# Mixed attention: the lone maximum matmul behind a chunk's values is issued beside the one in front of them

## The chip, the cores and the metric

One core of a Trainium2 chip runs the whole kernel. The metric is the device time of one execution in microseconds (us), median over runs; the profile comes from one further execution.

## The reference, cut to what matters

A decoder layer on x of 8 x 512 x 256: latent self-attention with 16 heads of 64, then the stage that matters here, then a router with eight experts. The stage is a causal self-attention of 16 heads of 16 dimensions plus a cross-attention of the same heads over 1601 context rows, their sum multiplied by Wp:

```python
att = jnp.einsum('bhqd,bhkd->bhqk', q, k) * scale
att = jnp.where(causal[None, None], att, -jnp.inf)
y = jnp.einsum('bhqk,bhkd->bhqd', jax.nn.softmax(att, axis=-1), v)
attc = jnp.einsum('bhqd,bhkd->bhqk', qc, kc) * scale
y = y + jnp.einsum('bhqk,bhkd->bhqd', jax.nn.softmax(attc, axis=-1), vc)
```

Both softmaxes subtract the exact maximum of each query row, so the kernel computes the logits twice: once with queries on the partitions, to take the maximum, and once with keys on the partitions, for the exponentials.

## The kernel before, in words

The stage is `mixed_attention` (L1076 to L1491). It runs 32 steps, one for each batch and group of four heads (a quad). A step has 17 **chunks** of 128 keys: chunks 0 to 3 are the self keys (chunk c has queries from 128 c on, so 512, 384, 256 and 128 columns), chunks 4 to 16 the context keys. A quad's four heads lie as j = 0, 1 (a free axis) and a = 0, 1 (partitions 0 to 63 and 64 to 127, the two **halves** of the array). Operands are split in high and low parts, stacked to 48 rows, so one head's matmul fills one half (`half`, L1386).

For each chunk TensorE does:

- `scores` (L1443), once for j = 0 and once for j = 1: two matmuls, one in each half, with 49 rows (the 49th carries the negated maximum), into one of two buffers d_pS. In self chunks small mask matmuls follow. ScalarE turns each buffer into exponentials (L1372, two per chunk).
- `values` (L1460): the exponentials of the chunk before, times the values, in eight matmuls of 32 columns of weights and all 128 rows, into d_pY.
- **Jobs** of `make` (L1390): the row maxima of the step to come. A `cross` or `self` job is one matmul of up to 512 columns in one half; `both` is two narrow ones in one half; `tail` four of 66 columns in one half; `rise` is a matmul against a difference of keys, whose positive part ScalarE takes (L1365), and `leap` uses that positive part. `turn` transposes the maxima and `sums` transposes the values' result; both use the whole array.

Each job writes one slot of d_pM, a **ring of three** (RING, L1100). A job's weight load waits until the slot's last user, three jobs earlier, has been read. VectorE reads the jobs in their order, one after the other (`read`, L1287: L1304 for cross, L1284 for self and both, L1309 for leap, L1314 for tail); a rise is read by ScalarE. The wait is at the head of `make`:

```python
if number - RING in rises:
    pe.wait_ge(risen, rises[number - RING] + 1)
elif number >= RING:
    pe.wait_ge(job_read, reads[number - RING] + 1)
```

Where a job stands is written out by hand in three tables (L1132 to L1140). BEFORE gives every chunk two jobs between its two `scores`; BETWEEN gives one job in front of `values` in 15 chunks (all but 0 and 2); AFTER gives one job behind `values` in the same 15 chunks. Behind it come `turn` or `sums` in chunks 0, 2, 11 and 13. The text below calls the jobs of a chunk the **first** and **second** (BEFORE), the **between** and the **after** job. Where a chunk has all four, the after job's slot is that of the same chunk's first job, and the between job's slot that of the previous chunk's after job. The last step makes no jobs for a next one. The order in which VectorE reads is the order of the numbers, and the diff leaves it as it is, but for one exchange of two self jobs.

The other queues stand apart: SyncE loads operands two steps ahead and moves each transposed row of maxima into its operand (`row`, L1217), GpSimd forms the key differences and the final sum.

Of the kernel before, what the change touches and what calls it, by code (L numbers as in the profile page):

```python
# [1075 lines left out]
def mixed_attention(nc, g):  # L1076
# [5 lines left out]
    with ExitStack() as ctx:  # L1082
# [40 lines left out]
        def pair(*job):  # L1123

            return [job + (a,) for a in range(2)]

        def rising(t, j, a):
# [3 lines left out]
        plain = [job for t in range(TT) for n in range(NB) for job in pair("cross", n, t, 1)]  # L1131
# [3 lines left out]
        BETWEEN = {1: plain[12], 3: plain[13], 4: plain[14], 5: ("leap", 0, 0, 1), 6: ("leap", 0, 0, 0), 7: ("leap", 1, 0, 1), 8: plain[15],  # L1135
                   9: ("leap", 1, 0, 0), 10: plain[16], 11: ("leap", 2, 0, 1), 12: plain[17], 13: ("leap", 2, 0, 0), 14: ("leap", 3, 0, 1),
                   15: ("leap", 3, 0, 0), 16: plain[18]}
        AFTER = {1: plain[19], 3: plain[20], 4: plain[21], 5: ("both", 0, 0), 6: ("both", 0, 1), 7: ("self", 2, 0, 0), 8: ("self", 2, 0, 1),
                 9: ("self", 2, 1, 0), 10: ("self", 2, 1, 1), 11: plain[22], 12: ("tail", 0, 0), 13: ("tail", 0, 1), 14: ("tail", 1, 0),
                 15: plain[23], 16: ("tail", 1, 1)}  # L1140

        jobs, reads, rises = [], {}, {}
        before, between, after = {}, {}, {}
# [3 lines left out]
        def add(job, at):  # L1147

            number = len(jobs)
            jobs.append((job, at))  # L1150
            family = FAMILY.get(job[0], job[0])
            first.setdefault((family, at), number)
            if family == "rise":
                first.setdefault(("cross", at), number)
                rises[number] = len(rises)
            else:
                reads[number] = len(reads)
            last_of[family, at] = number
            return number
# [5 lines left out]
        for it in range(STEPS):  # L1165
            more = it + 1 < STEPS
            for c in range(CH):
                before[it, c] = [add(job, it + 1) for job in BEFORE[c] if more]
                between[it, c] = [add(BETWEEN[c], it + 1)] if more and c in BETWEEN else []
                after[it, c] = [add(AFTER[c], it + 1)] if more and c in AFTER else []  # L1170
                if c == CROSS_TURN:
# [179 lines left out]
        def _(act):  # L1351
# [6 lines left out]
            def positive_part(number):  # L1358

                x = rises[number]  # L1360
                act.wait_ge(job_done, number + 1)
                if x >= RISES:
                    (_, t, j, a), at = jobs[rise_jobs[x - RISES]]
                    act.wait_ge(job_read, reads[place[("leap", t, j, a), at]] + 1)
                nc.scalar.activation(rise[:, x % RISES, :], pM[:, number % RING, :], ACT.Relu).then_inc(risen, 1)  # L1365

            for it in range(STEPS):
                for c in range(CH):
                    _, _, lo, n = chunk(c)
                    for j in range(2):  # L1370
                        act.wait_ge(st_done, (it * CH + c) * 2 + j + 1)
                        nc.scalar.activation(prob[0:n, prob_slot(it, c), 2 * j:2 * j + 2, lo:S], pS[0:n, j, :, lo:S], ACT.Exp,  # L1372
                                             scale=HW ** -0.5).then_inc(exp_done, 1)
                        if j == 0:
                            for number in before[it, c]:
                                if number in rises:
                                    positive_part(number)
                    if c == 0 and it > 0:
                        copy_sums(it - 1, 1)
                    if c == TT:  # L1380
                        copy_sums(it, 0)
# [3 lines left out]
        def _(pe):  # L1385
# [57 lines left out]
            def scores(it, c, j):  # L1443
                cross, b, lo, n = chunk(c)
                k = it % K
                keys, qry = (kc, qc) if cross else (ks, qs)
                if b == 0 and j == 0:
                    pe.wait_ge((cross_row if cross else self_row)[k], (it // K + 1) * 32)
                at_least(pe, exp_done, (it * CH + c) * 2 + j - 1)
                for a in range(2):  # L1450
                    last = nc.tensor.matmul(pS[0:n, j, a, lo:S], keys[k][half(a, PARTS + 1), j, b * P:b * P + n],  # L1451
                                            qry[k][half(a, PARTS + 1), j, lo:S], start=True, stop=bool(cross))
                if not cross:
                    for s in range(2):
                        for a in range(2):
                            last = nc.tensor.matmul(pS[:, j, a, lo:lo + P], g["id_half"][half(a, 64), s, :],
                                                    g["mask_t_half"][half(a, 64), s, :], start=False, stop=s == 1)
                last.then_inc(st_done, 1)

            def values(it, c):  # L1460
                cross, j, lo, n = chunk(c)
                k = it % K
                if c == 0:
                    pe.wait_ge(in_v[k], (it // K + 1) * 32)
                if j == 0:
                    at_least(pe, y_ready, 2 * it + cross)
                pe.wait_ge(exp_done, (it * CH + c) * 2 + 2)
                for h in range(4):
                    last = nc.tensor.matmul(pY[32 * h:32 * h + 32, lo:S], v[k][0:n, c, 32 * h:32 * h + 32],  # L1469
                                            prob[0:n, prob_slot(it, c), h, lo:S], start=j == 0, stop=c in (TT - 1, CH - 1))  # L1470
                last.then_inc(pv_done, 1)
# [3 lines left out]
            for it in range(STEPS):  # L1475
                for c in range(CH):
                    scores(it, c, 0)
                    for number in before[it, c]:
                        make(number)
                    scores(it, c, 1)  # L1480
                    for number in between[it, c]:
                        make(number)
                    if c > 0:
                        values(it, c - 1)
                    elif it > 0:
                        values(it - 1, CH - 1)
                    for number in after[it, c]:
                        make(number)
            values(STEPS - 1, CH - 1)
            for number in closing:  # L1490
                make(number)  # L1491
# [514 lines left out]
def decoder_layer(nc, i):  # L2006
    with ExitStack() as ctx:
# [24 lines left out]
        with ExitStack() as early:  # L2032
# [16 lines left out]
            latent_attention(nc, g)  # L2049
            cross_stage(nc, g, i)  # L2050
        mixed_attention(nc, g)
        late = Resources(nc, ctx)
        g["wi"] = [late.sb(f"wi_{k}", [P, DC, FI], F32) for k in range(WEIGHT_SLOTS)]
# [29 lines left out]
```

## Time and profile before

| What | us |
|---|---|
| median of three runs | 3006.58 (3004.12 to 3011.78) |
| the profiled execution | 2998.63 |
| its span | 2996.9 |
| TensorE busy in the span | 2690.3 (90%) |
| VectorE busy | 2097.7 (70%) |
| ScalarE busy | 1581.1 (53%) |
| mixed attention, about | 1165 to 2607 |

Times of the profile count from the span's start. In a timeline a row merges neighbours of the same kind (xN); its second number is the length of the whole group. A matmul's record runs from its start to the end of its last column in the pipeline, so neighbours overlap. PEld is the weight load, which is where a matmul's wait for a semaphore shows.

### The profile page before, as it was taken

Reading aid. Unit: us, or ns where it says so; the run is one execution under the profiler, and the core shown is the slowest. Engines: PE = TensorE matmul, PEld = TensorE weight load, DVE = VectorE, ACT = ScalarE, POOL = GpSimd, SP = SyncE. Lnnn points to the kernel's source line nnn. Section 1 sums busy time; section 2 is a strip of 40 time slices with the busy share of each in tenths; the row PEclk is TensorE's granted clock in tenths of the full one; section 3 lists DMA queues with packets and bytes.
Section 4 is the critical chain, followed back from the end, with each engine's and each line's share of the span. In section 5 each row is a group of like instructions: output and inputs, shape, how many; then the busy total and the mean of one; then the engine's idle time right before and its main releaser. Section 6 shows DMA issues by size and latency. Waiting matters only on the chain. (4 is left out here: it accounts for less than half of the span.)

```text
span 2996.9 us, 47889 instructions
## 1 busy us (share of the span) xinstructions
PE 2690.3 (90%) x17026; PEld 1552.5 (52%) x17026; DVE 2097.7 (70%) x5553; ACT 1581.1 (53%) x2120; POOL 684.7 (23%) x731
## 2 busy tenths in 40 slices
PE   6879999997888986999999999999999999765597
PEld 5646666664666653444444444444444444354487
DVE  5658888886355356888888888888888888267353
ACT  3424444443222220777777877877777777610232
POOL 1027777777000001000000000000000000016222
PEclk9979999999999995999999999999999999875799
DMA  7864444443698977433433443443343342042243
GB/s 236 314 209 133 134 135 133 133 134 97 230 305 293 323 266 175 96 78 70 98 81 72 93 88 75 84 98 73 76 98 80 71 96 52 23 128 69 53 127 64
DMA packets 276291, 389.15 MB, mean 130 GB/s; under 512 B 50285, under 2 KB 166347, under 8 KB 271856
## 3 DMA queue, kind: packets, MB, share of 16 engines
q1 hardware_dynamic: 258224, 358.04, 44.4%
q0 software_dynamic: 8640, 11.58, 1.8%
q10 hardware_dynamic: 9216, 16.78, 1.5%
q8 instruction: 125, 2.05, 0.3%
q14 instruction: 86, 0.70, 0.1%
HBM read 225.33 MB, written 164.86 MB: 130 GB/s over the span
## 5 line engine op out<-in xcount | busy, mean ns | idle before, releaser
L1372 ACT ACTIVATE d_prob<-d_pS 128x1024 f32<-128x1024 f32 (+4 forms) x1088 | 1001.7, 955 | 358.4 <-PE d_pS L1451 179.9
L1304 DVE TENSOR_REDUCE d_part<-d_pM 128x1 f32<-128x512 f32 x1040 | 674.3, 686 | 73.6 <-PE d_pM L1422 55.1
L1469 PE MATMUL d_pY<-d_prob,d_v 128*32 128x512 f32 (+4 forms) x4352 | 541.2, 569 | 0.6 <-ACT d_prob L1372 0.6
L1422 PE MATMUL d_pM<-d_kc,d_qc 48*128 48x512 f32 x1288 | 527.3, 466 | 7.8 <-DMA d_kc<-c1h 4.9
L1451 PE MATMUL d_pS<-d_qc,d_kc 49*128 49x512 f32 (+1 forms) x1664 | 484.3, 446 | 14.2 <-ACT d_prob L1372 14.2
L1422 PEld LDWEIGHTS d_pM<-d_kc,d_qc 48*128 48x128 f32 x1288 | 229.6, 189 | 231.5 <-DVE d_part L1304 116.8
L708 ACT ACTIVATE b_prob<-b_pS 128x1024 f32<-128x1024 f32 (+3 forms) x256 | 180.1, 705 | 309.7 <-PE b_pS L761 307.7
L675 DVE RECIPROCAL b_rec<-b_pY 128x128 f32<-128x128 f32 x256 | 242.9, 952 | 75.8 <-PE b_pY L780 75.8
L1284 DVE CUSTOM_DVE_ANT_0 d_larger<-d_pM,d_future 128x384 f32<-128x384 f32 (+3 forms) x512 | 227.9, 488 | 82.4 <-PE d_pM L1410 40.7
L1451 PEld LDWEIGHTS d_pS<-d_qc,d_kc 49*128 49x128 f32 (+1 forms) x1664 | 223.2, 181 | 68.4 <-ACT d_prob L1372 57.2
L655 DVE CUSTOM_DVE_ANT_0 b_masked<-b_pM,b_future 128x128 f32<-128x128 f32 (+3 forms) x512 | 223.0, 460 | 29.0 <-PE b_pM L742 21.9
L1265 POOL TENSOR_TENSOR d_z<-d_z,d_mean 128x256 f32<-128x256 f32 x32 | 23.5, 734 | 824.5 <-DVEq L1338 824.5
L1256 POOL TENSOR_TENSOR d_kd<-d_kc 128x1024 fp32r<-128x1024 f32 x31 | 73.9, 2384 | 507.5 <-DMA d_kc<-c1h 492.7
L760 PE MATMUL b_pS<-b_q,b_k 128*128 128x512 f32 (+3 forms) x512 | 180.7, 354 | 0.0
L1309 DVE CUSTOM_DVE_ANT_0 d_larger<-d_pM,d_rise 128x512 f32<-128x512 f32 x248 | 170.4, 687 | 4.4 <-PE d_pM L1422 0.5
L771 PE MATMUL b_pY<-b_prob,b_v 128*64 128x512 f32 (+3 forms) x1024 | 166.3, 445 | 1.2 <-POOL b_prob L611 1.2
L761 PE MATMUL b_pS<-b_q,b_k 97*128 97x512 f32 (+3 forms) x512 | 165.6, 324 | 0.0
L611 POOL TENSOR_SCALAR_AFFINE_SELECT b_prob<-b_prob 128x256 f32<-128x256 f32 x256 | 104.5, 408 | 237.5 <-ACT b_prob L708 237.2
L1469 PEld LDWEIGHTS d_pY<-d_prob,d_v 128*32 128x32 f32 (+1 forms) x4352 | 85.7, 108 | 136.0 <-issue 116.0
L1365 ACT ACTIVATE d_rise<-d_pM 128x512 f32<-128x512 f32 x248 | 148.4, 599 | 0.0
L760 PEld LDWEIGHTS b_pS<-b_q,b_k 128*128 128x128 f32 x512 | 97.4, 190 | 75.7 <-issue 74.2
L622 POOL TENSOR_TENSOR b_acc<-b_acc,b_prob 128x512 f32<-128x512 f32 (+1 forms) x128 | 128.9, 1007 | 10.7
(255 smaller groups left out, 4545.9 us busy)
## 6 DMA issues: line engine op xcount, KB each, us to landing
b_q<-q0h SPq DMA_DIRECT2D x128, 256.0 KB, 4.2
d_v<-v SPq DMA_DIRECT2D x32, 1024.0 KB
d_kc<-c1h SPq DMA_DIRECT2D x128, 200.2 KB, 6.9
v<-c_vx SPq DMA_DIRECT2D x32, 768.0 KB
q0h<-a_qh SPq DMA_DIRECT2D x16, 1024.0 KB, 4.5
q0l<-a_ql SPq DMA_DIRECT2D x16, 1024.0 KB, 7.4
b_q<-q0l SPq DMA_DIRECT2D x64, 256.0 KB, 4.1
z<-b_z ACTq DMA_DIRECT2D x64, 256.0 KB, 2.0
```

What stands on the lines that cost most here:

```text
L655: return nc.vector.tensor_tensor_reduce(masked[:, slot, lo:hi], pM[:, slot, lo:hi], future[:, S - w:S], -1.0, FAR, ALU.add, ALU.min, out)
L675: nc.vector.reciprocal(rec[k % 2][:, part], pY[:, 1, part]).then_inc(rec_done, 1)
L708: nc.scalar.activation(prob[k % 2][:, j, :, P * j:S], pS[:, j % 2, :, P * j:S], ACT.Exp, scale=HD ** -0.5).then_inc(exp_done, 1)
L760: nc.tensor.matmul(out, k1[b][:, P * j:P * (j + 1)], q1[k][:, h, P * j:S], start=True, stop=False)
L771: last = nc.tensor.matmul(pY[h * LD:(h + 1) * LD, 0, P * j:S], v[keys(it)][:, j, :], prob[k % 2][:, j, h, P * j:S], start=j == 0, stop=j = ...
L1284: return nc.vector.tensor_tensor_reduce(larger[:, slot, lo:hi], pM[:, slot, lo:hi], future[:, S - w:S], -1.0, FAR, ALU.add, ALU.min, out)
L1304: nc.vector.tensor_reduce(part[k][:, c, n:n + 1], pM[:, slot, :], AX.X, ALU.max, negate=True).then_inc(job_read, 1)
L1309: nc.vector.tensor_tensor_reduce(larger[:, slot, :], pM[:, slot, :], rise[:, x % RISES, :], -1.0, FAR, ALU.add, ALU.min, part[k][:, c, 1:2 ...
L1372: nc.scalar.activation(prob[0:n, prob_slot(it, c), 2 * j:2 * j + 2, lo:S], pS[0:n, j, :, lo:S], ACT.Exp, scale=HW ** -0.5).then_inc(exp_do ...
L1422: nc.tensor.matmul(pM[:, slot, :], qc[k][half(a, PARTS), j, t * P:(t + 1) * P], kc[k][half(a, PARTS), j, n * S:(n + 1) * S], start=True, s ...
L1451: last = nc.tensor.matmul(pS[0:n, j, a, lo:S], keys[k][half(a, PARTS + 1), j, b * P:b * P + n], qry[k][half(a, PARTS + 1), j, lo:S], start ...
L1469: last = nc.tensor.matmul(pY[32 * h:32 * h + 32, lo:S], v[k][0:n, c, 32 * h:32 * h + 32], prob[0:n, prob_slot(it, c), h, lo:S], start=j == ...
```

## The change

The tables exchange the after jobs of chunks 8 and 9, so that in every chunk the between and the after job lie in opposite halves of the array. The loop of TensorE then issues the after job directly behind the between job, ahead of `values`; `turn` and `sums` stay behind `values`. No operation is added or removed, and no other engine's program changes, except for the order of the two exchanged self jobs in what VectorE reads.

```diff
-        AFTER = {1: plain[19], 3: plain[20], 4: plain[21], 5: ("both", 0, 0), 6: ("both", 0, 1), 7: ("self", 2, 0, 0), 8: ("self", 2, 0, 1),
-                 9: ("self", 2, 1, 0), 10: ("self", 2, 1, 1), 11: plain[22], 12: ("tail", 0, 0), 13: ("tail", 0, 1), 14: ("tail", 1, 0),
+        AFTER = {1: plain[19], 3: plain[20], 4: plain[21], 5: ("both", 0, 0), 6: ("both", 0, 1), 7: ("self", 2, 0, 0), 8: ("self", 2, 1, 0),
+                 9: ("self", 2, 0, 1), 10: ("self", 2, 1, 1), 11: plain[22], 12: ("tail", 0, 0), 13: ("tail", 0, 1), 14: ("tail", 1, 0),
                  15: plain[23], 16: ("tail", 1, 1)}
...
                     scores(it, c, 1)
-                    for number in between[it, c]:
-                        make(number)
+                    for number in between[it, c] + after[it, c]:
+                        if jobs[number][0][0] not in ("turn", "sums"):
+                            make(number)
                     if c > 0:
                         values(it, c - 1)
                     elif it > 0:
                         values(it - 1, CH - 1)
                     for number in after[it, c]:
-                        make(number)
+                        if jobs[number][0][0] in ("turn", "sums"):
+                            make(number)
```

## Rows read from the trace of the kernel before

**Rows 1.** The page, part 1: busy time, share of the span, instructions

```profile
PE 2690.3 (90%) x17026; PEld 1552.5 (52%) x17026; DVE 2097.7 (70%) x5553; ACT 1581.1 (53%) x2120; POOL 684.7 (23%) x731
```

**Rows 2.** Stretches: PE, PEld, DVE, ACT, POOL busy; then TensorE's clock, DMA share, GB/s

```profile
1010.00:1110.00 100.00, 88.91 (x352) 62.04 (x352) 50.32 (x135) 25.92 (x44) 0.00 (x0) 1.00 0.83 277
1110.00:1210.00 100.00, 69.60 (x254) 37.95 (x253) 63.19 (x136) 13.82 (x21) 10.62 (x4) 0.66 0.74 191
...
1310.00:2510.00 1200.00, 1187.39 (x8838) 537.43 (x8834) 984.60 (x2470) 952.05 (x1194) 101.72 (x82) 1.00 0.39 84
```

**Rows 3.** Waits from 1310 to 2510 us: who for whom, us in total, times, longest

```profile
PEld d_pM L1422 <- DVE d_part L1304: 88.0, 162, 0.8
PEld d_pM L1427 <- DVE d_part L1304: 67.9, 81, 0.8
...
PEld d_pS L1451 <- ACT d_prob L1372: 37.7, 107, 0.5
```

**Rows 4.** Timeline, PE, values issued in chunks 0 and 1, and in the next chunk 0

```profile
1641.53 1.07 PE L1469 MATMUL d_pY<-d_prob,d_v 65*32 65x512 f32 x8
...
1644.10 1.07 PE L1469 MATMUL d_pY<-d_prob,d_v 128*32 128x512 f32 x8
...
1685.68 1.06 PE L1469 MATMUL d_pY<-d_prob,d_v 65*32 65x512 f32 x8
```

**Rows 5.** Timeline, PE, from the values issued in chunk 13 to those in chunk 14

```profile
1674.73 1.06 PE L1469 MATMUL d_pY<-d_prob,d_v 128*32 128x512 f32 x8
1675.73 0.63 PE L1427 MATMUL d_pM<-d_kc,d_qc 48*128 48x66 f32 x4
1676.29 0.28 PE L1432 MATMUL d_pM<-ident,d_negm 128*16 128x128 f32 x1
1676.50 0.50 PE L1451 MATMUL d_pS<-d_qc,d_kc 49*128 49x512 f32 x2
1676.84 0.55 PE L1422 MATMUL d_pM<-d_kc,d_qc 48*128 48x512 f32 x2
...
1677.78 1.06 PE L1469 MATMUL d_pY<-d_prob,d_v 128*32 128x512 f32 x8
```

**Rows 6.** Timeline, DVE, reads in chunks 1, 3, 12 (three rows) and 14

```profile
1643.62 3.89 DVE L1304 TENSOR_REDUCE d_part<-d_pM 128x1 f32<-128x512 f32 x6 [0.50 <-PE d_pM L1422]
...
1648.66 1.29 DVE L1304 TENSOR_REDUCE d_part<-d_pM 128x1 f32<-128x512 f32 x2 [0.16 <-DVE d_mean L1336]
...
1670.36 0.69 DVE L1304 TENSOR_REDUCE d_part<-d_pM 128x1 f32<-128x512 f32 x1 [0.73 <-PE d_pM L1422]
1670.97 0.25 DVE L1328 RECIPROCAL d_rec<-d_pM 128x16 f32<-128x16 f32 x1
...
1671.60 1.35 DVE L1304 TENSOR_REDUCE d_part<-d_pM 128x1 f32<-128x512 f32 x2
...
1677.27 1.29 DVE L1304 TENSOR_REDUCE d_part<-d_pM 128x1 f32<-128x512 f32 x2 [0.25 <-PE d_pM L1422]
```

**Rows 7.** Timeline, PE, from the values issued in chunk 11 to those in chunk 12

```profile
1668.83 1.06 PE L1469 MATMUL d_pY<-d_prob,d_v 128*32 128x512 f32 x8
1669.82 0.50 PE L1422 MATMUL d_pM<-d_kc,d_qc 48*128 48x512 f32 x1
1670.25 0.66 PE L1440 MATMUL d_pM<-ident,d_y 128*128 128x128 f32 x4
...
1671.73 0.49 PE L1422 MATMUL d_pM<-d_kc,d_qc 48*128 48x512 f32 x1
1672.15 1.07 PE L1469 MATMUL d_pY<-d_prob,d_v 128*32 128x512 f32 x8
```

**Rows 8.** Timeline, PE, values issued in chunks 2 and 3, chunk 3 after job

```profile
1646.31 0.85 PE L1469 MATMUL d_pY<-d_prob,d_v 128*32 128x384 f32 x8
...
1648.98 0.64 PE L1469 MATMUL d_pY<-d_prob,d_v 128*32 128x256 f32 x8
1649.55 0.50 PE L1422 MATMUL d_pM<-d_kc,d_qc 48*128 48x512 f32 x1
```

## The prediction, made before the changed kernel ran

> **What bounds the kernel now.** I read the page first: TensorE is busy 90% of the span, VectorE 70%, ScalarE 53% [rows 1]. Then the stretches: within mixed attention (1310 to 2510 us) TensorE is busy 1187 of 1200 us, VectorE 985, ScalarE 952, and TensorE's clock is at its upper level, 2.4 GHz [rows 2]. That looks like a stage bound by TensorE, but its matmuls overlap, so a busy TensorE says little. The waits say more: its weight loads stood 88.0 us (162 times) for VectorE's read of a cross job and 67.9 us (81 times) where a tail job was behind that wait; ScalarE held the scores back for 37.7 us [rows 3]. So part of the path runs through the ring: a job waits for a slot, the slot waits for a read. The sum is made from one step: it is 1685.68 - 1641.53 = 44.15 us long [rows 4], and 31 of the 32 steps make jobs for a next one.
>
> The pieces of the path come from chunk 14, where a turn stands between the after job and the scores, so that the scores start alone as they will after the change [rows 5]. Values of 512 columns hold the array 1675.73 - 1674.73 = 1.00 us until the next matmul. Two score matmuls in opposite halves start together (two take 0.50 us, as one does), and the first job starts 0.34 us after them (1676.50 to 1676.84). VectorE begins its read 0.43 us after that, at 1677.27 [rows 6], and one read lasts 0.69 us; with 0.05 us until a waiting weight load starts (1670.36 + 0.69 = 1671.05, then my estimate of the hand-over from the same 0.03 to 0.05 us between any end and start here) that is 0.74. A lone 512-column matmul in front of values costs 0.42 us (1671.73 to 1672.15), since the values need the whole array and start only as it ends [rows 7]; four tail matmuls cost 0.56 us (1675.73 to 1676.29).
>
> **The change, part by part.**
>
> *Removed behind the values.* The after job no longer stands in front of the next chunk's first scores. It ran in one half while the first score matmul could run in the other, so what goes is one start-to-start distance of 0.34 us per chunk, not a whole matmul. In chunk 12, where sums came behind it, its whole 0.43 us goes (1669.82 to 1670.25).
>
> *Added in front of the values.* The after job would start with the between job in the other half: no cost, if its slot is free. It is not. Its slot is that of the first job of the same chunk. Before, the values (1.00 us) and their change of array mode (0.42 us) stood between the two and covered the read. That cover is gone. The first job starts 0.34 us after the scores, its read starts 0.43 us later and ends 0.74 us later: the after job can start 1.17 us after the first job, while the array could take it after two more pairs at about 0.24 us each. The wait is some 0.7 us, and behind it in TensorE's queue stand the values, so the whole chunk waits, VectorE and ScalarE with it.
>
> *New length of a chunk*, values to values: 1.00 + 0.34 + 0.43 + 0.74 + 0.42 = 2.93 us with a 512-column after job. With a tail it is 3.07 (0.56 in place of 0.42). With a self or both job it is about 2.88 (an estimate: 384 columns are 0.05 us shorter; two matmuls of 128 the same).
>
> - Chunks 6 to 10: 2.88 each. 11 and 15: 2.93. 13 and 16: 3.07.
> - Chunk 14 has the turn: its read starts 1677.27 - 1674.73 = 2.54 us after the values, less the 0.56 of the tail that is no longer there, then 0.74 and 0.56: 3.28.
> - Chunk 12 has the sums: the first read starts at 1671.60, 2.77 after 1668.83, less 0.43; then 0.74 and 0.56: 3.64.
> - Chunk 1: the first read starts at 1643.62, 2.09 after the values of chunk 0; with 0.74 and 0.42: 3.25.
> - Chunk 3: values at 1646.31 [rows 8], the read, held up by the sums, at 1648.66, 2.35 later: 3.51.
> - Chunk 4 has narrower values (1648.98 to 1649.55, 0.57 us): 2.50. Chunk 5 narrower still (0.36, extrapolated, 0.21 per 128 columns): 2.24.
> - Chunks 0 and 2 have no between and after job. They only lose the old one in front: 2.20 and 1.97 (each about 0.24 to 0.43 below 2.63 and 2.21; the masks' small matmuls make this an estimate).
>
> Sum: 2.20 + 3.25 + 1.97 + 3.51 + 2.50 + 2.24 + 5 x 2.88 + 2.93 + 3.64 + 3.07 + 3.28 + 2.93 + 3.07 = 48.99 us. Against 44.15 that is +4.84 us per step, and over 31 steps **+150 us**.
>
> *The exchange of the after jobs of chunks 8 and 9.* Both are self jobs of 384 columns, read by the same instruction: nothing, in either order. The halves matter only where the two jobs really start together, and by the chain above they don't. If they did, a job in the same half would start 0.24 to 0.34 us later, in two chunks of 17.
>
> *Other queues.* Nothing is moved past a DMA. SyncE's loads are two steps ahead and get more time. GpSimd waits on the sums as before. ScalarE's work per step (952/1200 of 44.15, or 35 us) fits in 49. VectorE's three reads ahead of the first job's (second, between and after job of the chunk before, 0.61 us apart) end some 0.4 us before the first job does, so they do not add.
>
> The profiled execution took 2998.63 us; plus 150 that is 3149. The median of the runs lies 8 us higher, so the forecast for the median is **3156 us**, 5.0% slower.
>
> *A rule weighed.* The rows show pairs in opposite halves at no extra time, and a lone matmul at 0.42 us in front of values. By the Trainium skill, page "TensorE: Matmul & The Clock Gate", Part 3 on packing small matmuls, tiles in different row groups run concurrently and a packed group costs about one matmul. It speaks for the change, and by it alone the result would be the first rival below. The page "TensorEngine Tiling (Array Packing)", PSUM Bottleneck, speaks against: tiling speeds up TensorE but not the emptying of PSUM. By that rule, the reads' 0.74 us decide, and the sum stays at +150.
>
> **Rivals.**
>
> 1. *The pair really runs together, and the kernel gets faster.* Place: the after job's slot. It needs the first job's read to be over when the between job starts, some 0.5 us after the first job's start. Price: 15 chunks lose 0.34 us, 5.1 us a step, 158 in all: about 2849 us. VectorE would allow it (985/1200 of 44.15 is 36.2 us, below 39). Against it: 0.43 us before a read starts and 0.69 us of read are 1.12, more than twice 0.5, and no row shows a shorter one for 512 columns. 3%.
> 2. *One wait takes the place of another, at no cost.* Today the between job waits for the after job's read, and that wait vanishes. If the new wait were only as long, the time would stay at 3007 us. For it: the waits of rows 3 are there in most chunks. Against: the new path also holds the score pair, 0.34 us, and the old wait lets the array finish its pairs meanwhile. 4%.
> 3. *Milder.* Only chunks with a cross job first pay, and chunks 6 to 10 stay at their old lengths of some 2.5 us, because their first jobs are narrower or their reads start sooner: about 0.3 us less in five chunks, 1.5 us a step, 47 us less: 3110 us. 12%.
> 4. *Worse.* VectorE falls behind, so that the first job's read starts late. The margin is 0.4 us; if it is lost and 0.2 us more are paid in 12 chunks, that is 2.4 us a step: 3230 us. 8%.
>
> The forecast itself has 73%. A lower clock is no case of its own: the array would idle some 0.3 us in a chunk, near 90% busy, and a stretch with 88.91 of 100 us busy kept 2.4 GHz, while one with 69.60 shows 0.66 of it [rows 2].
>
> **How the numbers follow.** A measurement of this kernel can tell about 0.3%, 9 us, from no change. The range 3105 to 3195 us takes in the forecast with a fourth of its sum to either side and the milder case; left out are rivals 1, 2 and 4, together 15%. Faster by over 0.3%: 3%. Within 0.3%: 4%. Slower: 93%, from the forecast and rivals 3 and 4.
>
> **What the profile of the changed kernel would show.** A step of 49.0 us in place of 44.15. In the waits, a large new total of d_pM's weight loads behind VectorE's reads, some 0.5 to 0.7 us each, about 14 times a step. In the timeline, the after job alone in front of the values, starting some 1.17 us after the first job of its chunk, and behind the values two scores that start together. Outside this stage nothing moves. It would be wrong if the between and the after job started together in most chunks (rival 1), if the wait were below 0.3 us (rival 2), or if VectorE's reads stood without a gap (rival 4).

## The result, and the profile after

| | before | after |
|---|---|---|
| median of the runs, us | 3005.58 | 3260.77 (3225.94 to 3314.62) |
| ratio | | 1.0806, 95% interval 1.0732 to 1.0881 |
| profiled execution, us | 2998.63 | 3267.15 |
| its span, us | 2996.9 | 3265.4 |
| mean granted clock of TensorE, share of 2.4 GHz | 0.948 | 0.902 |

The change costs 255 us, where 150 were forecast. (The ratio leaves the slowest of the four runs out, which is 2.7% above the fastest; by the ratio the change costs 242 us.) The four runs differ far more than those of before, and in step with the clock: 3225.94 us at a mean granted clock of 0.919, 3254.38 at 0.907, 3267.15 at 0.902, 3314.62 at 0.883.

The page of the changed kernel, the engines' busy time; it answers to [rows 1]:

```profile
PE 2858.5 (88%) x17026; PEld 1604.5 (49%) x17026; DVE 2095.7 (64%) x5553; ACT 1583.6 (48%) x2120; POOL 682.6 (21%) x731
```

VectorE and ScalarE do the work they did before, over a longer span. TensorE has 168 us more of busy time for the same 17026 matmuls: part of them ran slower. The clock's row in the 40 slices of the same page shows where:

```profile
PEclk9989999998999959979997689979997989976699
```

From slice 15 on, in mixed attention, the clock is repeatedly below full. To see both parts of the loss, take two steps. These are the starts of the values issued in chunk 1 of steps 2 and 3, and of steps 10 and 11 (timeline, TensorE):

```profile
1310.51 1.07 PE L1469 MATMUL d_pY<-d_prob,d_v 128*32 128x512 f32 x8
...
1359.58 1.06 PE L1469 MATMUL d_pY<-d_prob,d_v 128*32 128x512 f32 x8
...
1722.66 1.06 PE L1469 MATMUL d_pY<-d_prob,d_v 128*32 128x512 f32 x8
...
1784.10 1.06 PE L1469 MATMUL d_pY<-d_prob,d_v 128*32 128x512 f32 x8
```

Step 2 took 49.07 us; 48.99 was the sum of the prediction. Step 10 took 61.44. The stretches of these steps (columns as in [rows 2]: length; busy us of PE, PEld, DVE, ACT, POOL; clock, DMA share, GB/s):

```profile
1310.50:1359.60 49.10, 45.00 (x330) 19.79 (x330) 36.21 (x92) 35.14 (x45) 3.68 (x3) 1.00 0.35 75
1719.40:1730.60 11.20, 10.35 (x95) 4.71 (x91) 8.84 (x16) 6.97 (x12) 1.28 (x2) 1.00 0.38 103
1730.80:1764.90 34.10, 34.09 (x134) 13.69 (x131) 16.27 (x52) 17.10 (x21) 2.35 (x1) 0.50 0.39 73
```

In step 2 the clock stays at 1.00. In step 10 it falls to 0.50, that is 1.2 GHz, at 1730.8 us and stays there for 34.1 us, though TensorE is busy for all of them. Ahead of the fall TensorE was busy 10.35 of 11.20 us, or 92%. In the steps whose clock stayed up it was busy 92% of chunks 1 to 4 as well, so the busy share does not tell which step falls. The trace's record of the granted clock has 19 such low stretches in this stage of the changed kernel, 304 us in all, every one beginning in chunk 4, 5 or 6 of a step and lasting 3.4 to 34.1 us; the kernel before had two, of 3.4 us each. Besides, the clock, low where the stage begins in both kernels, rose at 1203 us before and at 1236 after. That later rise need not be the work of the change: in e1_swap_only and e8_before_short below, which keep the old order, it came at 1226 and 1228 us.

Now a chunk at full clock, chunk 15 of step 2 (timeline of TensorE, then the reads of VectorE), which answers to [rows 5, 6]:

```profile
1348.17 1.06 PE L1469 MATMUL d_pY<-d_prob,d_v 128*32 128x512 f32 x8
1349.17 0.50 PE L1451 MATMUL d_pS<-d_qc,d_kc 49*128 49x512 f32 x2
1349.50 0.40 PE L1422 MATMUL d_pM<-d_kc,d_qc 48*128 48x512 f32 x2
1349.73 0.39 PE L1451 MATMUL d_pS<-d_qc,d_kc 49*128 49x512 f32 x2
1349.96 0.40 PE L1422 MATMUL d_pM<-d_kc,d_qc 48*128 48x512 f32 x1
1350.68 0.49 PE L1422 MATMUL d_pM<-d_kc,d_qc 48*128 48x512 f32 x1 [0.32 <-DVE d_part L1304]
1351.10 0.64 PE L1469 MATMUL d_pY<-d_prob,d_v 128*32 128x512 f32 x4
```

```profile
1349.93 1.29 DVE L1304 TENSOR_REDUCE d_part<-d_pM 128x1 f32<-128x512 f32 x2 [0.83 <-PE d_pM L1422]
```

Read it from the values at 1348.17: 1.00 us to the scores, 0.33 to the first job (1349.50), 0.43 to its read (1349.93), 0.75 to the after job (1350.68), 0.42 to the next values: 2.93 us. The between job stands at 1349.96, alone; its partner comes 0.72 us later. The two jobs that the change puts together do not start together: in chunks 7 to 16 of every step the after job starts 0.55 to 0.73 us behind the between job.

The waits, in 1400 us of the stage, against [rows 3]:

```profile
PEld d_pM L1422 <- DVE d_part L1304: 90.3, 133, 0.8
...
PE d_pM L1422 <- DVE d_part L1304: 37.8, 127, 0.4
```

The wait of the weight loads for VectorE's reads is no larger than before (90.3 us in 1400, against 88.0 in 1200). All rows of weight loads of d_pM that wait for VectorE add up to less: 319.5 us in 1400, against 444.9 in 1200. The wait moved from the between job, where scores were still running in the array, to the after job, where nothing is left to run. What shows it is the last row: the array itself (PE, not PEld) idles until VectorE has read. Such rows add up to 92.7 us in these 1400, and the kernel before has none.

### The profile page after: what moved, and what is told of

It is laid out like the page before. It is cut to its first block and busy times, and to the rows that moved or that the text cites. A ratio compares the mean times of both kernels' runs of the same rounds, so it can differ in the third digit from the quotient of the medians.

```text
span 3265.4 us, 47889 instructions
## 1 busy us (share of the span) xinstructions
PE 2858.5 (88%) x17026; PEld 1604.5 (49%) x17026; DVE 2095.7 (64%) x5553; ACT 1583.6 (48%) x2120; POOL 682.6 (21%) x731
## 5 line engine op out<-in xcount | busy, mean ns | idle before, releaser
L1469 PE MATMUL d_pY<-d_prob,d_v 128*32 128x512 f32 (+4 forms) x4352 | 599.0, 626 | 0.6 <-ACT d_prob L1372 0.6
L1422 PE MATMUL d_pM<-d_kc,d_qc 48*128 48x512 f32 x1288 | 508.6, 465 | 48.6 <-DVE d_part L1304 43.9
L1451 PE MATMUL d_pS<-d_qc,d_kc 49*128 49x512 f32 (+1 forms) x1664 | 416.4, 498 | 2.3 <-ACT d_prob L1372 2.3
L1451 PEld LDWEIGHTS d_pS<-d_qc,d_kc 49*128 49x128 f32 (+1 forms) x1664 | 173.1, 205 | 353.2 <-ACT d_prob L1372 168.6
```

The lines of the kernel that those rows point to most:

```text
L1422: nc.tensor.matmul(pM[:, slot, :], qc[k][half(a, PARTS), j, t * P:(t + 1) * P], kc[k][half(a, PARTS), j, n * S:(n + 1) * S], start=True, s ...
```

## The experiments

Five questions, twelve kernels. "Step" is the length of a step in which the clock stays up, "low" the number of low stretches in the stage of the profiled execution and their sum. Ratios are to the kernel before, measured beside each.

| run | median, us | ratio (95% interval) | step, us | low |
|---|---|---|---|---|
| before | 3005 to 3007 | 1 | 44.17 | 2, 7 us |
| changed kernel | 3260.77 | 1.0806 (1.0732 to 1.0881) | 49.08 | 19, 304 us |
| e1_swap_only | 3007.61 | 1.0006 (0.9992 to 1.0020) | 44.17 | 3, 20 us |
| e2_order_only | 3266.73 | none given, 3208.97 to 3328.98 | 49.08 | 17, 160 us |
| e3_fill3 | 3150.71 | 1.0485 (1.0460 to 1.0509) | 49.10 | 1, 3 us |
| e3c_fill_early | 3155.18 | 1.0499 (1.0476 to 1.0522) | 49.09 | 4, 14 us |
| e3e_fill_chunk3 | 3182.36 | 1.0584 (1.0553 to 1.0614) | 49.09 | 8, 89 us |
| e3d_fill_late | 3230.87 | 1.0775 (1.0722 to 1.0829) | 49.09 | 19, 212 us |
| e5_before_fill3 | 3262.87 | 1.0850 (1.0806 to 1.0894) | 50.64 | 7, 116 us |
| e6_first_ahead_fill | 3069.39 | 1.0215 (1.0195 to 1.0235) | 46.53 | 0 |
| e7_after_short_fill | 3001.53 | 1.0003 (0.9986 to 1.0020) | 44.30 | 0 |
| e8_before_short | 3009.80 | 1.0007 (0.9992 to 1.0022) | 44.17 | 4, 14 us |
| e4_both_behind | 3142.15 | 1.0456 (1.0429 to 1.0484) | 48.65 | 0 |
| e9_before_hold | 3005.68 | 0.9994 (0.9979 to 1.0009) | 44.26 | 0 |

### Which half of the change does it: the exchange or the order?

e1_swap_only is the kernel before with the new table:

```diff
-        AFTER = {1: plain[19], 3: plain[20], 4: plain[21], 5: ("both", 0, 0), 6: ("both", 0, 1), 7: ("self", 2, 0, 0), 8: ("self", 2, 0, 1),
-                 9: ("self", 2, 1, 0), 10: ("self", 2, 1, 1), 11: plain[22], 12: ("tail", 0, 0), 13: ("tail", 0, 1), 14: ("tail", 1, 0),
+        AFTER = {1: plain[19], 3: plain[20], 4: plain[21], 5: ("both", 0, 0), 6: ("both", 0, 1), 7: ("self", 2, 0, 0), 8: ("self", 2, 1, 0),
+                 9: ("self", 2, 0, 1), 10: ("self", 2, 1, 1), 11: plain[22], 12: ("tail", 0, 0), 13: ("tail", 0, 1), 14: ("tail", 1, 0),
```

> The kernel before with the exchange of the after jobs of chunks 8 and 9 alone. My theory (the loss is the wait for the first job's read, 4.9 us in each of 31 steps, plus TensorE's clock at its lower level in some of them): the exchange does nothing, 3005 us within 9 us, steps of 44.2 us. Rival (the halves of the exchanged jobs matter, a job in the wrong half costs a start-to-start distance): a few tenths of a us per step, up to 15 us in all, in either direction.

Measured: 3007.61 us, ratio 1.0006, chunks 8 and 9 at 2.52 us each as before. The exchange does nothing.

e2_order_only is the changed kernel with that table put back.

> The changed issue order with the tables of before (after jobs of chunks 8 and 9 not exchanged). My theory: the order does all of the damage, the exchange none: the chunks as in the changed kernel, 49.1 us in a step whose clock stays up, and the low clock in some: 3200 to 3320 us. Rival (the pair in the same half in chunk 8 costs, or the exchange moves the spells of low clock): chunk 8 longer than 2.89 us by 0.2 us or more.

Measured: 3266.73 us, a step 49.08, chunk 8 at 2.89 us as in the changed kernel. The order does all of it. Its four runs spread over 120 us, and their mean granted clocks from 0.876 to 0.924.

### Is the rest of the loss the clock?

e3_fill3 adds work inside the wait: each between job's matmul is issued three times into its slot.

```diff
+        lone = {number for numbers in between.values() for number in numbers}
...
-                    nc.tensor.matmul(pM[:, slot, :], qc[k][half(a, PARTS), j, t * P:(t + 1) * P], kc[k][half(a, PARTS), j, n * S:(n + 1) * S],
-                                     start=True, stop=True).then_inc(job_done, 1)
+                    for _ in range(3 if number in lone else 1):
+                        last = nc.tensor.matmul(pM[:, slot, :], qc[k][half(a, PARTS), j, t * P:(t + 1) * P],
+                                                kc[k][half(a, PARTS), j, n * S:(n + 1) * S], start=True, stop=True)
+                    last.then_inc(job_done, 1)
```

> The changed kernel with each between job's matmul issued three times in a row (the same product into the same slot, so 465 jobs give 930 more matmuls of 512 columns). My theory: the two repeats, 0.47 us, lie inside the wait of some 0.7 us, so they cost nothing on the path, and the array is busy through it, so the clock stays at 2.4 GHz: every step 49.1 us, 3155 us, over 90 us faster than the changed kernel although it does more. Rival (the long steps come from VectorE or ScalarE being late, and the low clock only accompanies them): no faster than the changed kernel, about 3260 us. Second rival (the matmuls are on the path): 15 x 0.47 us more per step, 3450 us or more.

Measured: 3150.71 us. With 930 matmuls more it is 110 us faster than the changed kernel. Its steps are 48.9 to 49.1 us, but for the first and last. The stretch of 1400 us in its stage has TensorE busy throughout and the clock at 1.00:

```profile
1310.00:2710.00 1400.00, 1399.99 (x10138) 717.50 (x10132) 1035.72 (x2606) 1002.40 (x1255) 102.99 (x84) 1.00 0.35 73
```

So the wait is really there for the repeats to hide in, and the 110 us by which the changed kernel is slower than this one go with the clock. The rival, that long steps come from late engines, falls: nothing but TensorE's filler changed.

Three more fill only some chunks. Chunks 1, 3 and 4 (`if c < 5`):

> The changed kernel with the between job's matmul issued three times in chunks 1, 3 and 4 alone. In the changed kernel's profile every low stretch of the clock begins in chunk 4, 5 or 6 of a step. My theory: what lets it fall is the sparse work of chunks 1 to 4, ahead of it, so filling these three waits is enough or nearly: 3150 to 3190 us, few or no low stretches. Rival (the wait in the cross chunks 5 to 12 lets it fall): still some 3240 to 3280 us.

Chunks 7 to 16 (`if c > 6`):

> The changed kernel with the between job's matmul issued three times in chunks 7 to 16 alone. My theory: the clock still falls in chunks 4 to 6, as what stands ahead of them is as it was; it may come back sooner. 3200 to 3260 us. Rival (the wait in the later chunks counts): 3155 us, as with all filled.

Chunk 3 (`if c == 3`):

> The changed kernel with the repeats in chunk 3 alone, the chunk with the longest wait (sums, and no after job in the chunk before), to see how little holds the clock. My theory (the clock falls on the sparse work of chunks 1 to 4 together): part of the gain, 3160 to 3230 us, fewer or shorter low stretches than the changed kernel's 19. Rival (chunk 3's wait alone): 3155 us, four low stretches or fewer, as with three chunks filled.

Measured: 3155.18, 3230.87 and 3182.36 us. Repeats in three chunks of 17 ahead of where the clock falls do nearly as much as in all 15; repeats behind that place leave 19 low stretches, which begin in chunks 4 to 6 as before; chunk 3 alone gives most of the gain. All three came out as expected. So what decides about the fall lies in chunks 1 to 4, where scores and values are narrower. It is not TensorE's busy share alone. Below, the first row is the stage of e4_both_behind (a later question), whose profiled execution has no low stretch. The second is e3c_fill_early just ahead of one of its four falls:

```profile
1310.00:2710.00 1400.00, 1289.99 (x9375) 542.24 (x9372) 1021.31 (x2622) 1049.26 (x1265) 102.64 (x84) 1.00 0.35 73
...
1644.50:1655.70 11.20, 11.14 (x95) 5.74 (x98) 9.29 (x16) 6.98 (x13) 1.30 (x2) 1.00 0.56 142
```

The clock stayed up through 1400 us with TensorE busy 92%, and 96% in chunks 1 to 4. It fell with TensorE busy 11.14 of 11.20 us.

e5_before_fill3 is the kernel before with the same repeats, the control.

> The kernel before with each between job's matmul issued three times, the control for the repeats: here the values stand right behind the between job, with no wait for the repeats to hide in. My theory: 0.47 us more in each of 15 chunks, 7.0 us a step, 3005 + 218 = 3223 us, 3190 to 3240. Rival (repeats are cheap anywhere, so that hiding them in the changed kernel proves no wait): below 3100 us.

Measured: 3262.87 us, above the expected 3190 to 3240. The step is 50.64 us, 6.5 more than before in place of 7.0, so the repeats do cost on the path where there is no wait: that part holds, and 31 x 6.5 = 201 us. The other 55 us are the clock again, which I had not expected here. A stretch of its trace just ahead of a fall:

```profile
1541.40:1552.60 11.20, 11.09 (x97) 5.85 (x94) 8.90 (x15) 7.09 (x12) 1.29 (x2) 1.00 0.46 136
```

TensorE was busy 11.09 of 11.20 us before this fall, 99% again. Which property of the work it follows was not settled.

### Is the path really: scores, first job, its read, after job?

e6_first_ahead_fill takes the scores out of that path. It also has the early repeats, so that the clock does not blur it, and is read against e3c_fill_early (3155.18 us).

```diff
+                    for number in before[it, c][:1]:
+                        make(number)
                     scores(it, c, 0)
-                    for number in before[it, c]:
+                    for number in before[it, c][1:]:
                         make(number)
```

> The changed kernel with the first job of each chunk issued ahead of the chunk's first scores, and with the repeats in chunks 1, 3 and 4 that hold the clock. To be read against e3c_fill_early. My theory (the path is values, scores, first job, its read, after job): the 0.34 us of scores leave the path and 0.10 us come back as the first job is no longer overlapped: 0.24 us less in some 14 chunks, 45.7 us a step, 3045 to 3070 us against 3155. Rival (the wait is for something other than the first job's read): 3150 to 3160 us.

Measured: 3069.39 us, 86 less; a step 46.53, 2.56 less where I expected 3.4, and the time just inside the expected range. Chunks 7 to 11 and 13 to 16 are 0.19 to 0.24 us shorter, as computed. Chunks 3 and 12, where the sums occupy VectorE when the first job is done, gain 0 and 0.04, and chunk 5 loses 0.08. The mechanism holds; I had counted some of those among the 14 chunks.

e7_after_short_fill cuts the read itself, again against e3c_fill_early:

```diff
-                    nc.vector.tensor_reduce(part[k][:, c, n:n + 1], pM[:, slot, :], AX.X, ALU.max, negate=True).then_inc(job_read, 1)
+                    wide = 64 if number in leads else S
+                    nc.vector.tensor_reduce(part[k][:, c, n:n + 1], pM[:, slot, 0:wide], AX.X, ALU.max, negate=True).then_inc(job_read, 1)
```

`leads` are the first jobs of all chunks.

> As e3c_fill_early, but VectorE reads only 64 of the 512 columns of each cross job that stands first in a chunk (that part of the maximum is left out). Such a read should last 0.23 us in place of 0.69, from the 0.43 us of the 264-column one. My theory: 12 chunks have such a job and an after job behind it, and lose the 0.46 us, less in chunks 1, 3 and 4 where the repeats then fill the gap: some 4.8 us a step, 2990 to 3030 us against 3155. Rival (the read is not what the after job waits for): at most the VectorE time saved shows somewhere, 3130 to 3160 us.

Measured: 3001.53 us, a step 44.30: 4.79 less, 4.8 expected. Chunk 16 of its trace, first TensorE, then VectorE (the line numbers have moved by three to five):

```profile
1683.15 0.40 PE L1426 MATMUL d_pM<-d_kc,d_qc 48*128 48x512 f32 x2
...
1683.87 0.63 PE L1432 MATMUL d_pM<-d_kc,d_qc 48*128 48x66 f32 x4
1684.42 1.06 PE L1474 MATMUL d_pY<-d_prob,d_v 128*32 128x512 f32 x8
```

```profile
1683.59 1.42 DVE L1307 TENSOR_REDUCE d_part<-d_pM 128x1 f32<-128x64 f32 x3 [0.39 <-PE d_pM L1426]
```

The after job (here a tail) starts 0.72 us behind the first job, against 1.17 in chunk 16 of step 2 of the changed kernel (1352.38 to 1353.55) and 1.18 in its chunk 15, shown above.

e8_before_short makes the same cut in the kernel before.

> The kernel before with the same short reads (the same part of the maximum left out), the control for the run above. My theory: before the change the first job's read was covered by the values and is not on the path, so cutting it gives little: 2975 to 3005 us. Rival (VectorE's total work sets the pace of any of these kernels): 14 reads shorter by 0.46 us, 6 us a step, 2815 to 2850 us.

Measured: 3009.80 us, ratio 1.0007; the step is 44.17 with the cut and without. So 14 reads of VectorE a step, each 0.46 us shorter, are worth 154 us in the changed order and nothing in the old one. This pair is the clearest proof: before, the values covered that read.

### Can the pair be had without the wait?

e4_both_behind puts both jobs behind the values:

```diff
-                    for number in between[it, c] + after[it, c]:
-                        if jobs[number][0][0] not in ("turn", "sums"):
-                            make(number)
...
-                    for number in after[it, c]:
-                        if jobs[number][0][0] in ("turn", "sums"):
-                            make(number)
+                    for number in between[it, c] + after[it, c]:
+                        make(number)
```

> The changed tables, but between and after job both issued behind the values, as the pair of opposite halves. My theory: the loss comes from a read with nothing to cover it. Here the values, 1.00 us, stand between the first job and the after job, and the between job no longer waits for the last chunk's after job with the values behind it, so neither wait is on the path: steps of about 40 us, set by ScalarE's 35 us and VectorE's 36 us of work and the array's own, 2850 to 2960 us, faster than both kernels. Rival (pairing costs or gains nothing, the next chunk's jobs wait for VectorE instead, which has four reads of 0.61 us to do per chunk): 44 to 45 us per step, 3000 to 3030 us.

Measured: 3142.15 us, outside both my range and the rival's. (One of its four runs took 3233.69 us at a mean granted clock of 0.909, the others 0.945 to 0.951, so the clock can fall here too.) Its timeline shows why (TensorE, then VectorE):

```profile
1853.56 0.49 PE L1422 MATMUL d_pM<-d_kc,d_qc 48*128 48x512 f32 x1
1853.56 0.44 PE L1410 MATMUL d_pM<-d_ks,d_qs 48*128 48x384 f32 x1
...
1854.08 0.39 PE L1422 MATMUL d_pM<-d_kc,d_qc 48*128 48x512 f32 x1
1854.83 0.50 PE L1416 MATMUL d_pM<-d_kd,d_qc 48*128 48x512 f32 x1 [0.37 <-DVE d_part L1304]
1854.84 0.73 PE L1451 MATMUL d_pS<-d_qc,d_kc 49*128 49x512 f32 x2
1855.50 1.07 PE L1469 MATMUL d_pY<-d_prob,d_v 128*32 128x512 f32 x8
```

```profile
1854.09 0.69 DVE L1304 TENSOR_REDUCE d_part<-d_pM 128x1 f32<-128x512 f32 x1 [0.54 <-PE d_pM L1422]
```

Here the two jobs do start together, at 1853.56, and it buys nothing: the second job of the chunk, three places behind the between job, waits 1.27 us from that job's start, and the second scores (1854.84) and the values (1855.50) wait behind it. I had looked at the wait I was removing and not at the next one. With four jobs between two groups of values and a ring of three, whichever job is the fourth waits for the read of the first, wherever the four begin. Only what the array does meanwhile, and what stands behind the fourth, can be chosen. The kernel before has the fastest of the four orders tried (its own, the changed one, e6 and e4): its first of the four overlaps the scores, is read while the scores and two more jobs run, and only the matmul between it and the values is late.

### Is there something to gain in the kernel before?

e9_before_hold issues the rise matmul of chunks 3, 4 and 5 twice, against the few low stretches of the kernel before.

```diff
+                    for _ in range(2 if (t, j) == (0, 0) or (t, j, a) == (1, 0, 1) else 1):
+                        last = nc.tensor.matmul(pM[:, slot, :], qc[k][half(a, PARTS), j, t * P:(t + 1) * P],
+                                                kd[at % 2][half(a, PARTS), j, :], start=True, stop=True)
+                    last.then_inc(job_done, 1)
```

> The kernel before with the rise matmul of chunks 3, 4 and 5 issued twice, in front of waits that are there anyway (for VectorE's read in chunk 3, for ScalarE in 4 and 5). The kernel before has a few low stretches of the clock too. My theory: no cost on the path, 44.2 us a step, and fewer low stretches: 0 to 12 us faster than before, 2993 to 3005 us. Rival (the repeats delay the second scores, and with them ScalarE): 0.2 us in each of three chunks, 19 us slower, 3024 us.

Measured: 3005.68 us, ratio 0.9994 with 1 inside its interval. No low stretch in its profiled execution, but chunk 3 is 0.08 us longer in each step. Neither wins clearly: no version beat the kernel before.

## Why the prediction was wrong

- **The new wait: right, and so was its size.** The path values, scores, first job, read, after job was forecast at 2.93 us and is 2.93; the step at 48.99 and is 49.08. Two chunks missed, in opposite directions: chunk 6 took 2.96 us (2.88 forecast), chunk 16 took 3.02 (3.07). e3_fill3 and e3c_fill_early, which nearly hold the clock (one and four low stretches), run at 3150.71 and 3155.18 us against a forecast of 3156 for the kernel. e7 against e8 shows that the uncovered read is the cause, e6 that the scores are on the path.
- **The step that failed: "A lower clock is no case of its own".** The prediction put the clock's term at nothing. It compared a busy share near 90% with one stretch of another stage at 88.91 of 100 us busy that kept 2.4 GHz [rows 2], and took busy share for what keeps the clock. In the changed kernel the clock fell behind 11.20 us with 10.35 busy, and in e5 behind 11.20 us with 11.09 busy. The missing term is the difference of the medians to the filled kernel, 3260.77 - 3150.71 = 110 us (104 without the slowest run). In the profiled execution the stage from its first values to its last grew from 1401.0 to 1671.4 us, 270 in all: 31 steps at 4.91 us are 152, and the other 118 us go with the 19 low stretches and, for about 12 us by the share below, the later rise at the stage's start, which kernels without the change show too. A low stretch costs about 0.36 of its length: 12.4 us (61.44 - 49.08) for one of 34.1.
- **Why not half of its length?** Inside a low stretch chunks 7 to 10 last 4.48 to 4.49 us against 2.88. The new wait is still there. In chunk 7 of step 10 VectorE starts the first job's read at 1741.46 and needs 0.69 us as ever; the after job starts at 1742.20:

```profile
1740.80 0.63 PE L1416 MATMUL d_pM<-d_kd,d_qc 48*128 48x512 f32 x1
...
1742.20 0.68 PE L1410 MATMUL d_pM<-d_ks,d_qs 48*128 48x384 f32 x1
```

  Values to values (1738.34 to 1742.82) the same path is 1.86 + 0.60 + 0.66 + 0.74 + 0.62 = 4.48 us: the terms with TensorE's work grew, the read did not.
- **Rival 1, the pair runs together and gains:** it does not run together here. Where it does, in e4, the gain does not arrive.
- **Rival 2, one wait for another at no cost:** half true. The total of the waits did not grow, but in the new place the array has nothing to run meanwhile, and the path is 4.9 us longer a step.
- **Rival 3, the self and both chunks pay nothing:** no. Chunks 7 to 10 lasted 2.87 to 2.89 us, 2.88 forecast; chunk 6 2.96.
- **Rival 4, VectorE falls behind:** no. Its reads had a gap of 0.83 us before the first job's, in the row above. The rival's time, 3230 us, is nearer the result, for another reason.
- **The exchange of two jobs at nothing:** right (e1, e2).
- **The two rules.** By the Trainium skill, "TensorE: Matmul & The Clock Gate", Part 3, tiles in different row groups run concurrently. The traces agree: both jobs start at 1853.56 in e4. By the Trainium skill, "TensorEngine Tiling (Array Packing)", PSUM Bottleneck, tiling speeds up TensorE but not the emptying of PSUM. The runs agree: 0.46 us off each of 14 reads a step is worth 154 us in the changed order (e7).
- **A sign I named wrongly:** the large new total of weight loads waiting for VectorE. It did not appear (319.5 us in 1400, against 444.9 in 1200 before). The new sign was idle time of the array itself, 92.7 us where there had been none.

## What to carry to other kernels

Before a producer's work is moved ahead of a barrier, count the buffers it fills between two barriers: with more jobs than slots the last one waits for the first one's read, and moving a job only chooses what stands behind that wait. Two independent matmuls in opposite halves are worth something only if both slots are free when the first is issued. And when a change thins the work of an array near its full clock, give the lower clock a chance and a price of its own, whatever the mean busy share says; a repeated matmul inside a wait shows how much of a loss is the clock, if a control shows that the wait is there (here 110 us in e3, while in e5 the same repeats cost 6.5 us a step).

## What the runs showed of the hardware

- TensorE's clock fell to 1.2 GHz with the engine busy for 92% of the 11.2 us before (the changed kernel) and for 99% (e5, e3c), and stayed at 2.4 GHz through 1400 us at 92% (e4, profiled execution). Once low it stayed so for up to 34.1 us, while TensorE was busy 34.09 of them.
- With the clock at half, a chunk took 4.48 us in place of 2.88: VectorE's read kept its 0.69 us.
- 930 useless matmuls made the kernel 110 us faster, 3150.71 against 3260.77 us.
- The falls came without a long gap. In chunks 1 to 4 of the steps whose clock was up there, TensorE's longest idle was 0.36 us in the changed kernel and 0.10 us in the kernel before, which has two falls. Repeats put into three waits a step took the low stretches from 19 to 4.
- Two executions of one program differ by 89 us (3225.94 and 3314.62), with the mean granted clock at 0.919 and 0.883.
